# Three attention stages of a four-layer block: the scores behind the rows' maxima computed from bf16 copies of queries and keys

## The edit

Layers 0, 1 and 2 get bf16 tiles beside the fp32 tiles of queries and keys. ScalarE writes each of them from the same PSUM bank in an instruction of its own, ahead of the fp32 one: two instead of one for each key projection, eight instead of four for each query projection. The scores for the maxima read the bf16 tiles; the scores for the exponential still read the fp32 ones. Signals for "kept" are raised by the last, fp32, write as before.

```diff
         self.q4 = [t("queries_of_one_head", [P, KD, 4, self.tok]) for _ in range(2)]
+        self.qb4 = [t("queries_of_one_head_bf16", [P, KD, 4, self.tok], BF16) for _ in range(2)]
         self.kT = [t("keys_T", [P, KD, self.tok]) for _ in range(2)]
+        self.kb = [t("keys_bf16", [P, KD, self.tok], BF16) for _ in range(2)]
@@ pe_scores_for_max
-                mm = t.matmul(c.banks[j][:, i * P:(i + 1) * P], self.q4[g % 2][r, m, i, ts], self.kT[g % 2][r, m, ts],
+                mm = t.matmul(c.banks[j][:, i * P:(i + 1) * P], self.qb4[g % 2][r, m, i, ts], self.kb[g % 2][r, m, ts],
                               start=not self.mask and i == 0, stop=True, skip_group_check=True)
@@ act_project
         if kind == "k":
+            a.activation(self.kb[g % 2][:, m, :], bank, ACT.Identity, bias=self.bk[:, m:m + 1]).then_inc(*c.astep.up())
             a.activation(self.kT[g % 2][:, m, :], bank, ACT.Identity, bias=self.bk[:, m:m + 1]).then_inc(*self.k_kept.up())
             return
         for i in range(4):
-            a.activation(self.q4[g % 2][:, m, i, :], bank, ACT.Identity, scale=c.sixteens[:, i:i + 1],
-                         bias=self.bq4[:, m, i:i + 1]).then_inc(*(self.q_kept if i == 3 else c.astep).up())
+            for rough in (True, False):
+                a.activation((self.qb4 if rough else self.q4)[g % 2][:, m, i, :], bank, ACT.Identity, scale=c.sixteens[:, i:i + 1],
+                             bias=self.bq4[:, m, i:i + 1]).then_inc(*(c.astep if rough or i < 3 else self.q_kept).up())
```

## The computation

```python
Q = q @ Wq + bq
K = k @ Wk + bk
V = v @ Wv + bv
Q = Q.reshape(B, Nq, NHEAD, D_HEAD).transpose(0, 2, 1, 3)
K = K.reshape(B, Nk, NHEAD, D_HEAD).transpose(0, 2, 1, 3)
V = V.reshape(B, Nk, NHEAD, D_HEAD).transpose(0, 2, 1, 3)
scores = jnp.einsum('bhqd,bhkd->bhqk', Q, K) / jnp.sqrt(jnp.float32(D_HEAD))
attn = jax.nn.softmax(scores, axis=-1)
context = jnp.einsum('bhqk,bhkd->bhqd', attn, V)
context = context.transpose(0, 2, 1, 3).reshape(B, Nq, D_MODEL)
out = context @ Wo + bo
```

## The kernel as it stood

| | |
|---|---|
| Time, median of 3 runs | 2674.6 us (2674.44 to 2674.71) |
| Time of the profiled execution | 2682.66 us, span 2681.4 us |
| Busy share of the span: PE, PEld, DVE, ACT, POOL | 87%, 64%, 46%, 25%, 20% |
| Share of the chain that ended last: PE, DVE, ACT, POOL | 75%, 10%, 5%, 5% |
| Scores for the maxima (L1001), share of that chain | 4% |
| Query copies (L1104): number, median duration | 64 in the trace, 778 ns |
| Granted clock of TensorE over the profiled execution | 0.919 |

### Profiler output for the unedited kernel

How to read it: one execution, slowest core, us unless ns; L and a number is a source line. 1 busy time by engine, 2 the same in 40 slices (tenths; PEclk the granted TensorE clock), 3 DMA queues, 4 the chain that set the end, 5 groups by cost and what they waited for, 6 DMA issues and landing times.

```text
span 2681.4 us, 39813 instructions
## 1 busy us (share of the span) xinstructions
PE 2324.8 (87%) x16201; PEld 1717.4 (64%) x16201; DVE 1244.8 (46%) x2480; ACT 675.2 (25%) x1346; POOL 535.9 (20%) x690
## 2 busy tenths in 40 slices
PE   6996799679996999957997999899799999998676
PEld 3565688445556999934662455678566666674665
DVE  3554122244453222225567877677232332333997
ACT  2331112122211111112333433122233323323110
POOL 2112100332223100052112222100000000001886
PEclk9997899789997999977998999999899999998777
DMA  2002778201004289921001111932100000000000
GB/s 83 2 2 85 271 279 290 65 12 35 11 7 163 81 302 335 325 81 40 2 2 47 63 63 69 340 110 94 63 1 1 1 1 1 0 17 0 9 11 14
DMA packets 63853, 226.40 MB, mean 84 GB/s; under 512 B 13733, under 2 KB 38837, under 8 KB 48697
## 3 DMA queue, kind: packets, MB, share of 16 engines
q1 hardware_dynamic: 59064, 211.27, 22.1%
q0 software_dynamic: 4608, 12.59, 1.4%
HBM read 182.39 MB, written 41.43 MB: 83 GB/s over the span
## 4 chain that ended last, share of the span: by engine, by line
PE 75%; DVE 10%; ACT 5%; POOL 5%; issue 4%; DMA 1%; SPq 0%; DVEq 0%; POOLq 0%; ACTq 0%
PE bank L1428 12%; PE bank L1442 6%; PE bank L1974 4%; PE bank L1916 4%; PE bank L1863 4%; PE bank L1023 4%; PE bank L1001 4%; PE bank L1046 4%; PE bank L139 3%; PE bank L979 3%; PE bank L465 3%; PE bank L409 2%; PE bank L1014 2%; PE bank L398 2%; PE bank L522 2%
## 5 line engine op out<-in xcount | busy, mean ns | idle before, releaser
L1428 PE MATMUL bank<-block_T,expert_w 128*128 128x128 f32 (+1 forms) x2352 | 280.1, 278 | 1.6 <-issue 1.6
L1428 PEld LDWEIGHTS bank<-block_T,expert_w 128*128 128x128 f32 (+1 forms) x2352 | 271.3, 189 | 14.3 <-issue 9.3
L152 POOL TENSOR_SCALAR ln_var_eps<-ln_mean_var 128x1 f32<-128x1 f32 x128 | 31.2, 244 | 1237.4 <-DVE ln_mean_var L147 1237.0
L1598 DVE TENSOR_TENSOR hidden<-silu,bank 128x256 f32<-128x256 f32 x202 | 78.7, 389 | 306.2 <-ACT silu L1490 306.2
L1113 ACT ACTIVATE probsT<-bank 128x512 f32<-128x512 f32 x192 | 104.2, 594 | 376.4 <-PE bank L1023 376.4
L1162 DVE TENSOR_REDUCE row_max<-bank 128x4 bf16<-128x512 f32 x192 | 123.5, 685 | 134.7 <-PE bank L1001 134.7
L1490 ACT ACTIVATE silu<-bank 128x256 f32<-128x256 f32 x202 | 72.5, 359 | 416.8 <-PE bank L1428 416.8
L139 PE MATMUL bank<-identity,x_normed 128*128 128x128 f32 x256 | 57.8, 315 | 106.0 <-DVE x_normed L160 77.2
L2361 PE MATMUL bank<-identity,xpert_weight_parts 128*128 128x128 f32 x512 | 95.4, 372 | 59.1 <-POOL xpert_weight_parts L2631 59.1
L1667 POOL DMA_INDIRECT gathered<-sorted_y,pos_int x48 | 47.9, 999 | 491.4 <-DMA sorted_y<-block_out 479.6
L1442 PE MATMUL bank<-expert_w,hidden 128*128 128x256 f32 (+1 forms) x588 | 141.6, 383 | 0.0
(11 more groups left out here) (286 smaller groups left out, 4596.3 us busy)
## 6 DMA issues: line engine op xcount, KB each, us to landing
expert_w<-in_L_experts SPq DMA_DIRECT2D x39, 1536.0 KB, 9.0
expert_w<-in_L_experts SPq DMA_DIRECT2D x23, 2176.0 KB, 8.7
combine_exp_rows<-slot_logits SPq DMA_DIRECT2D x16, 1024.0 KB, 3.8
expert_w<-in_expert_w SPq DMA_DIRECT2D x11, 1024.0 KB, 7.6
dispatch<-combine_exp_rows SPq DMA_DIRECT2D x10, 1024.0 KB, 4.8
block_rows<-sorted_x SPq DMA_DIRECT2D x62, 128.0 KB, 8.6
sorted_y<-block_out SPq DMA_DIRECT2D x62, 128.0 KB, 8.7
slot_logits<-combine_exp_rows SPq DMA_DIRECT2D x6, 1024.0 KB, 5.4
```

The costliest lines, as they stand in the source:

```text
L1428: mm = t.matmul(c.banks[o][0:m, at:at + P], w[:, col:col + m], x_in[:, k, :], start=k == 0, stop=k == KD - 1)
```

## Measured

New time over old: 1.0067, so slower.

| | before | changed |
|---|---|---|
| Time, median | 2674.65 us (2674.44 to 2674.83) | 2692.68 us (2690.55 to 2694.59) |
| Ratio to before, 95% interval | | 1.0067 (1.005 to 1.0085) |
| Span of the profiled execution | 2681.4 us | 2689.3 us |
| Last weight load of layer 2's output projections starts at | 1414.5 us | 1434.0 us |
| The three stages, each from its first query copy to its last output projection | 713.5 us | 729.8 us |

The kernel became 18 us slower. The two spans differ by less than the times, because the layer 3 stage, which the change doesn't touch, took 445 us in the profiled execution of before and 434 us in that of the changed kernel (first to last of its bf16 scores). The point where the three changed stages end is the better mark in the traces: 19.5 us later, 2 us of it from a first load that landed later. The three stages themselves took 16.3 us more.

A forecast was written before the change was run, and what follows sets the result against it. TensorE was taken to bound the three attention stages in most steps, ScalarE twice per group. Saving 65 us and adding 60 us gave 5 us less, partly returned to a lower clock: about even, 2672 us, range 2655 to 2692 us.

The forecast's parts named there:

- The bf16 scores: Scores for the maxima, three attention stages: 0.76 us saved a unit, 65 us in all, 5 of it at the low clock.
- The waits on the copies: TensorE waiting for the bank during doubled query copies: 20 us at stage starts, 25, 8 and 7 us later, together 60.
- The sum of the two: Three attention stages: 65 us saved by bf16 scores against 60 us of added waits, 5 us less.
- The clock: Matmuls at a lower clock after the longer waits: some of the 5 us saving given back, leaving about even.
- The rival in the forecast: Query-copy waits of 4 to 5 us lower the clock, exponentials queue: 1 to 2 us at 15 places, 2692 us; slower: 0.29.
- Its other half: On ScalarE, exponentials queued behind eight query copies hold the values' product; no separate size given.

## Looking back

### Why the prediction was wrong

The forecast was 2672 us, about even, in a range up to 2692 us; measured were 2692.7 us, just outside, and slower by 0.67%. The main cause of the loss: ScalarE's copies of the queries out of PSUM doubled, from four to eight for each projection, on a path where TensorE waits for the bank. With these copies alone, and the scores left in fp32, the kernel took 2748.9 us against 2678.4 us, 70 us more, and the bf16 scores gave back only 56 us of that. (The times come from runs in which before itself differed by 4 us; inside the traces the three stages grew by 71.8 us with the copies alone and by 16.3 us with the whole change.) The step that failed is the clock that TensorE comes back with from such a wait: 2 or 3 us were allowed for it, and it cost about 16.

- **The bf16 scores.** 0.76 us a unit was right: the trace after has 0.33 us for a unit's eight matmuls where 1.09 us stood. A unit is a block of 128 rows and 8 heads. The sum was put at 65 us for the units on the path and those at a low clock. It was 56 us, by the kernel with copies alone against the changed one; 9 us too much.
- **The waits on the copies.** Put at 60 us for the three stages: 20 at their starts, 25 for the first query projection of each later group, 15 for the second. TensorE's waits on query copies went from 31.0 to 82.5 us, 51.5 us more; 9 us too much as well. The places were right: a wait of 2.8 us became one of 5.5 us, and the second projection of groups 2 and 3 (groups of four blocks, counted from 0), hidden before, now showed in layers 0 and 2.
- **The sum of the two** was forecast as 5 us saved, and 56 - 51.5 is again about 5 us saved. Both terms were 9 us too large, and that they cancelled is luck.
- **The clock.** Two or three us were allowed for matmuls at a lower clock after the longer waits. This term failed. Take the nine waits on query copies that lie behind an output projection, three in each stage. Behind 2.8 us of copies the kernel before had come back at a granted clock of 1.00 in seven of them and 0.62 in two; behind 5.5 us the changed kernel came back at 0.50 to 0.67, and behind one of them the product of exponentials and values took 1.86 us in place of 1.01. With eight matmuls that nothing reads in each of the nine waits, the clock stayed at 1.00 and the kernel took 2676.0 us, against 2691.6 us for the changed kernel beside it. So the fallen clock cost 15.6 us at these nine places, measured against a clock that never falls there; by an estimate from the two places at 0.62, some 3 us of such a loss were in the kernel before already. The further waits, at the stages' starts and at group 1's first projection, weren't filled; behind group 1's first projection the clock is low in either kernel (0.63 to 0.68 before, 0.50 to 0.65 changed), and what they add is open.
- **The rival in the forecast**, that the granted clock falls behind waits of 4 to 5 us at 1 to 2 us a place, and the kernel ends at 2692 us, came true in this half: 1.7 us on average at nine places, not 15. The trace of the kernel before had the same engine at both speeds, 1.09 and 2.03 us for one kind of work, and the first steps behind a doubled wait should have been priced with both. Its other half, exponentials queued behind eight copies, isn't seen as a cost: the kernel with the waits filled has the same queue on ScalarE and is level with the kernel before.

A counterexample to blaming the bf16 matmuls for the clock: with the copies made and the scores in fp32, the granted clock behind all nine of these waits was 0.50 to 0.62 as well. And with the bf16 tiles rounded by VectorE from the fp32 tiles in SBUF, 1.2 us for a query projection, ScalarE's path stayed as it was (31.7 us of waits) and the kernel took 2627.0 us, 0.979 of before. The idea of bf16 scores was good; where the copies were made turned it into a loss.

What stays open: why the bf16 scores were worth 56 us and not 65, and how the last few us split between the unfilled waits, the keys' added copies and the first load, which landed 2 us later in one trace.

### What to carry to other kernels

When work is added to an engine that holds a shared PSUM bank, count the wait of the engine that comes next for that bank, and then price the first steps behind the wait at TensorE's low clock if its rows show both speeds. Make a second, rounded copy from the first one in SBUF on an engine with time to spare, behind the release of the bank. If a wait can't be shortened, matmuls that nothing reads can tell how much of its price is the clock: 15.6 us here, beside a change that cost 18.

### What the runs showed of the hardware

- Behind nine waits of 5.5 us in which TensorE was busy for 0.82 us, the granted clock of the next 4.5 us was 0.50 to 0.67; behind the same nine with 4.28 us busy it was 1.00. Behind nine waits of 2.8 us with 0.82 us busy it was 1.00 seven times and 0.62 twice, and behind three of 2.8 us with 0.18 us busy 0.63 to 0.68.
- ScalarE's copy of a 128x512 PSUM bank to SBUF took 0.67 us in a row of eight, with a bf16 or an fp32 output alike: the narrower output saved nothing.
- The layer 3 stage, the same in all kernels, took between 434 and 445 us from one trace to the next, with a mean granted clock of 0.97 in the shortest and 0.95 in the longest. The whole kernel before ranged from 2674 to 2689 us on one chip and from 2669 to 2690 us on another; differences of a few us are read at a point ahead of that stage.
